# Expert tiles of 256 rows: gate and up weights as the stationary operand, copied and split per tile, and no turns behind the activation

## The chip, the cores and the metric

The kernel runs on one core of one Trainium2 chip. The metric is the device time of one execution in microseconds (us). A core has TensorE (PE; its weight loads are listed as PEld), VectorE (DVE), ScalarE (ACT), GpSimd (POOL) and SyncE (SP, here a queue of DMAs), which run side by side and meet at semaphores.

## The reference, cut to what matters

```python
# x: 16 sequences of 256 tokens, 128 channels (4096 tokens)
mod = (silu(c) @ wmod).reshape(16, 6, 1, -1)      # shifts, scales, gates
h = layernorm(x) * (1 + ca) + sa
x = x + ga * attn(h)             # an RWKV-like recurrence over time, Wk Wv Wr Wo
h = layernorm(x) * (1 + cb) + sb
logits = h @ gate_w.T            # 8 experts, each token gets two of them
for e in range(8):               # F = 512
    y = silu(h @ w1[e].T) * (h @ w3[e].T)
    out = out + wte[:, e:e + 1] * (y @ w2[e].T)
x = x + gb * out
```

## The kernel before

The work falls into two phases. In the first, eight chunks of 512 tokens (`step(c)` on TensorE, ScalarE and VectorE, called by `front`) go through the first norm, the three projections, the recurrence as scans over time, the output projection, the second norm and the routing. For every token the routed row (128 channels, the number of its result row, its weight) is scattered to a DRAM table with a region for each expert (`rows_d`); POOL issues these scatters (L503), 16 for each pair of the first four chunks and 8 for each of the last four.

In the second phase the rows are read back as tiles, each of one expert only. `SURE` = 25 tiles are certain once four chunks are routed; a first table (`plan_sure`) names their rows and experts, a second table (`plan_rest`, `table2_ready`) the remaining ones. There are always NT = 71 tiles of 128 rows, as each expert's rows may end inside a tile; tiles without rows read dummy rows. The first tiles run among the work of the last chunk (`last_chunk` on VectorE, `turn_last`, `logits_last`, `ranks` on TensorE, `rows_last`, `likely_last` on ScalarE).

A tile `s` on TensorE (`tile_step`, L732): `gate_up` (L703) multiplies the turned rows by w1 and w3, where the rows, turned to channels on partitions, are the stationary operand and 512 weight columns the moving one. Precision is held by a split: X = xTh + xTl and w = w13h + w13, both halves in fp32r, and three products (high x high, high x low, low x high), so six matmuls of 512 columns. Then `turn_x` (L659) turns the rows of tile s+1, `turn_h` (L715) turns the activation of tile s-1 in four 128x128 pieces, and `down` (L723) multiplies that of tile s-2 by w2 in f32, four matmuls of two passes each. ScalarE does silu (L961) and weighs the result (L971), VectorE splits X (`take_x`, L1366 and L1368), multiplies silu and up (`hidden`, L1375) and copies the turned activation (`take_h`, L1381; ScalarE for the last 15, L966). POOL sends each tile's results to their result rows with an indirect DMA (`send`, L484), and SP reloads the tile buffer, a ring of 8, when that has landed. After that SP fetches the two result rows of every token chunk by chunk, and VectorE adds, gates and finishes them.

The weights of gate and up are split during the chunks: POOL loads the high halves (8 DMAs with a cast to fp32r, L466), ScalarE writes their negatives (`negate_high`, L920), POOL adds the full weights onto these by 8 accumulating DMAs (`add_low`, L474), which leaves the low halves.

In ScalarE's `step` the order around the change is: factors, rtop (L879, TensorE's next projection of r waits for it), inverse deviations (L816, L818), copy of x (`take_x1`, L821), rexp (L886), first norm (L834). VectorE's `norm2` (L1057) waits for the copy of x.

## Time and profile before

| | |
|---|---|
| median of 3 runs | 358.11 us (357.69 to 358.33) |
| the profiled execution | 357.81 us |
| its span, first to last instruction | 356.0 us |
| TensorE busy | 306.7 us (86%) |
| VectorE busy | 257.1 us (72%) |
| ScalarE busy | 185.7 us (52%) |
| GpSimd busy | 154.3 us (43%) |

The span in 40 slices of 8.9 us; a digit is the busy share in tenths, PEclk the granted clock of TensorE in tenths of full speed:

```profile
PE   8797777777697587989999999999999999999960
DVE  5699978989899988667666666665666666577761
ACT  4769799799974745353333333333333333555530
POOL 2060001177777677755667333333333333333340
PEclk9989999899969559999999999999999999999996
```

The first 15 slices are the chunks, where VectorE is fullest; the rest are the tiles, where TensorE is. In rows of the timeline the columns are start, duration, engine, line, operation, output and inputs, count, and in brackets the idle time before it and who ended it. Instructions of TensorE overlap, so their pace is read from the distance of starts, not from durations.

### The profile page before, as it was taken

The numbers are of one execution on the slowest core, as the hardware profiler recorded it, in microseconds if no ns is written. First come the engines' busy times: TensorE is split into PE (matmuls) and PEld (weight loads), VectorE is DVE, ScalarE is ACT, GpSimd is POOL, SyncE is SP. The second block draws the span as 40 slices with busy tenths as digits, with TensorE's granted clock in tenths as the row PEclk, the third lists the DMA queues.
The fourth block names the chain that finished last, engine by engine and source line by source line (L and its number), as shares of the span: only waits on it lengthen the run. The fifth ranks groups of instructions, "written<-read, shape, count | busy, mean of one in ns | idle before, by whom it ended". The sixth has DMA issues, their size and how long they took to land.

```text
span 356.0 us, 7579 instructions
## 1 busy us (share of the span) xinstructions
PE 306.7 (86%) x1787; PEld 238.0 (67%) x1788; DVE 257.1 (72%) x763; ACT 185.7 (52%) x351; POOL 154.3 (43%) x186
## 2 busy tenths in 40 slices
PE   8797777777697587989999999999999999999960
PEld 4343433434364375768888888888888888888850
DVE  5699978989899988667666666665666666577761
ACT  4769799799974745353333333333333333555530
POOL 2060001177777677755667333333333333333340
PEclk9989999899969559999999999999999999999996
DMA  7789207341095132121333225111111121454941
GB/s 241 220 236 413 91 0 119 55 103 52 30 170 137 49 85 69 61 62 52 85 91 83 62 75 147 45 45 45 45 45 45 45 60 46 112 157 118 302 129 45
DMA packets 29913, 36.22 MB, mean 102 GB/s; under 512 B 4877, under 2 KB 21937, under 8 KB 29760
## 3 DMA queue, kind: packets, MB, share of 16 engines
q1 hardware_dynamic: 22560, 18.47, 19.9%
q0 software_dynamic: 6624, 16.86, 17.0%
q10 hardware_dynamic: 704, 0.60, 0.5%
q8 instruction: 11, 0.18, 0.2%
q14 instruction: 14, 0.11, 0.1%
HBM read 24.27 MB, written 12.09 MB: 102 GB/s over the span
## 4 chain that ended last, share of the span: by engine, by line
PE 55%; DVE 22%; ACT 10%; issue 8%; DMA 2%; DVEq 1%; POOL 1%; ACTq 0%; POOLq 0%; SPq 0%
PE bank L728 17%; PE bank L711 9%; PE bank L712 9%; PE bank L713 9%; PE bank L720 8%; DVE pmax L1102 3%; PE bank L661 2%; DVE arena L1119 2%; ACT hT L859 2%; DVE xn L1057 2%; DVE bn L1029 1%; DVE arena L1138 1%; DVE arena L1130 1%; ACT rtop L879 1%; DVE arena L1134 1%
## 5 line engine op out<-in xcount | busy, mean ns | idle before, releaser
L484 POOL DMA_INDIRECT choice_rows<-arena,X x71 | 70.1, 988 | 111.0 <-ACT arena L971 95.2
L728 PE MATMUL bank<-w,arena 128*128 x568 | 75.6, 276 | 1.9 <-DVE xTl L1368 1.0
L971 ACT ACTIVATE arena<-bank,X 128x128 f32<-128x128 f32 x71 | 26.2, 369 | 93.8 <-PE bank L728 93.8
L728 PEld LDWEIGHTS bank<-w,arena 128*128 128x128 f32 x568 | 69.1, 192 | 3.2 <-issue 3.1
L1366 DVE CAST xTh<-bank 128x128 fp32r<-128x128 f32 x71 | 20.7, 291 | 64.4 <-PE bank L661 63.3
L711 PE MATMUL bank<-w13h,xTh 128*128 x142 | 62.8, 442 | 1.1 <-DVE xTl L1368 1.1
L713 PE MATMUL bank<-w13h,xTl 128*128 x142 | 56.6, 398 | 0.0
L712 PE MATMUL bank<-w,xTh 128*128 x142 | 56.5, 398 | 0.0
L961 ACT ACTIVATE arena<-bank 128x512 f32<-128x512 f32 x71 | 42.4, 599 | 23.6 <-PE bank L713 23.6
L1375 DVE TENSOR_TENSOR arena<-arena,bank 128x512 f32<-128x512 f32 x71 | 48.2, 678 | 2.7 <-ACT arena L961 2.5
L720 PE MATMUL bank<-ident,arena 128*128 128x128 f32 x284 | 42.8, 273 | 2.3 <-DVE arena L1381 1.6
L556 PE MATMUL bank<-hT,wnow 128*128 128x512 f32 x48 | 28.6, 679 | 18.1 <-ACT hT L859 7.9
L503 POOL DMA_INDIRECT expert_rows<-hrow,slot x32 | 35.3, 1103 | 13.8 <-issue 13.8
L720 PEld LDWEIGHTS bank<-ident,arena 128*128 128x128 f32 x284 | 32.9, 140 | 9.4 <-issue 2.3
L1381 DVE COPY arena<-bank 128x512 f32<-128x512 f32 x56 | 38.2, 683 | 0.0
L503 POOL DMA_INDIRECT expert_rows<-hrow,slot_last x32 | 31.0, 969 | 9.6 <-issue 9.4
L713 PEld LDWEIGHTS bank<-w13h,xTl 128*128 128x128 f32 x142 | 26.9, 190 | 6.6
L711 PEld LDWEIGHTS bank<-w13h,xTh 128*128 128x128 f32 x142 | 27.2, 192 | 4.6 <-issue 1.5
L712 PEld LDWEIGHTS bank<-w,xTh 128*128 128x128 f32 x142 | 27.2, 192 | 3.2
L557 PE MATMUL bank<-hT,wprev 128*128 128x512 f32 x48 | 27.1, 649 | 0.0
L556 PEld LDWEIGHTS bank<-hT,wnow 128*128 128x128 f32 x48 | 7.9, 199 | 28.0 <-ACT rtop L879 9.1
L474 POOL DMA_DIRECT2D w<-in_w x8 | 7.3, 1259 | 36.7 <-ACT w L920 36.7
(186 smaller groups left out, 459.0 us busy)
## 6 DMA issues: line engine op xcount, KB each, us to landing
X<-expert_rows SPq DMA_DIRECT2D x71, 65.0 KB, 1.9
w13h<-in_w POOLq DMA_DIRECT2D x8, 512.0 KB, 13.5
w<-in_w POOLq DMA_DIRECT2D x8, 512.0 KB, 8.0
hrow<-choice_rows SPq DMA_DIRECT2D x7, 512.0 KB, 4.1
w<-in_w SPq DMA_DIRECT2D x1, 2048.0 KB, 11.0
out<-xs SPq DMA_DIRECT2D x7, 256.0 KB, 5.0
choice_rows<-arena,X POOLq DMA_INDIRECT x71, 2.5
expert_rows<-padrow SPq DMA_DIRECT2D x16, 65.0 KB, 4.0
```

The source lines that it names most:

```text
L484: pool.indirect_dma_start(y_d, bass.IndirectOffsetOnAxis(ap=X[b][:, C:C + 1].bitcast(U32), axis=0), yy[b][:], None, bounds_check=2 * TOKEN ...
L503: pool.indirect_dma_start(rows_d, bass.IndirectOffsetOnAxis(ap=places[:, g, t:t + 1].bitcast(U32), axis=0), hrow[:, q % 2, t // TILES, g, ...
L556: pe.matmul(seq2(dst[:]), wnow[:, n, :], hT[:, buf, :, 1:], start=True, stop=False)
L557: pe.matmul(seq2(dst[:]), wprev[:, n, :], hT[:, buf, :, 0:T], start=False, stop=True).then_inc(S(done), 1)
L711: pe.matmul(dst[b % 2][:], xh, wh, start=True, stop=False)
L712: pe.matmul(dst[b % 2][:], xh, wl, start=False, stop=False)
L713: pe.matmul(dst[b % 2][:], xl, wh, start=False, stop=True).then_inc(S(done), 1)
L720: m = pe.transpose(pHt[:, k * P:(k + 1) * P], hh[b % 2][:, k * P:(k + 1) * P], ident[:])
L728: m = pe.matmul(pY, hhT[b % 2][:, k * P:(k + 1) * P], w2[:, bass.ds(off + k * P, P)], start=k == 0, stop=k == FB - 1)
L961: act.activation(sg[b % 2][:], pGate[b % 2][:], ACT.Silu).then_inc(S("silu_ready"), 1)
L1375: dve.tensor_tensor(hh[b % 2][:], sg[b % 2][:], pUp[b % 2][:], ALU.mult).then_inc(S("h_ready"), 1)
L1381: dve.tensor_copy(hhT[b % 2][:], pHt[:]).then_inc(S("hT_done"), 1)
```

## The change

Tiles have 256 rows (`TP`), NT becomes 39, SURE 9, and each tile buffer `X` holds two rows per partition. The weights of gate and up become the stationary operand: for every tile ScalarE copies the expert's 2 x 512 weight columns with a rounding to fp32r (`high_weights`, buffer `wh`), VectorE subtracts these from the full weights (`low_weights`, buffer `wl`), both double-buffered and made two tiles ahead. The turned rows of the tile, 256 columns, are the moving operand, so the products come out with the hidden units on partitions, and `down` takes them as they are: `turn_h`, `take_h` and the bank pHt fall away. The tile runs in two halves of 256 hidden units, each with its own gate and up bank. ScalarE now makes the high half of X (`high_x`), VectorE the low half (`low_x`). The full weights come by two SP loads behind w2; the split in the chunks (`negate_high`, `add_low`, POOL's loads) is gone.

Moved besides: rtop of ScalarE's `step` behind the copy of x; VectorE's wait for its copy of the logits from the end of a step to behind the statistics of the next; in the last chunk's work `turn_last` to tile 0, `logits_last` to tile 1, the last `ranks` to tile 2, the plan of the second table to tiles 3 and 4 and its output to tile 6; POOL does the last two scatter rounds with three sends at fixed places between (`SENDS`), each send being two DMAs.

```diff
-NT = (2 * TOKENS + E * (P - 1)) // P
+NT = (2 * TOKENS + E * (TP - 1)) // TP
-HEAD = 2 * RING
+HEAD = RING
...
+            sp.dma_start(w13[:, 0:E * F], w1_d).then_inc(S("w13_loaded"), 16)
+            sp.dma_start(w13[:, E * F:], w3_d).then_inc(S("w13_loaded"), 16)
...
-                pool.indirect_dma_start(
-                    y_d, bass.IndirectOffsetOnAxis(ap=X[b][:, C:C + 1].bitcast(U32), axis=0), yy[b][:], None,
-                    bounds_check=2 * TOKENS - 1, oob_is_err=False).then_inc(S(f"y_landed{b}"), 16)
-
+                for k in range(HALVES):
+                    pool.indirect_dma_start(
+                        y_d, bass.IndirectOffsetOnAxis(ap=X[b][:, k, C:C + 1].bitcast(U32), axis=0), yy[b][:, k, :], None,
+                        bounds_check=2 * TOKENS - 1, oob_is_err=False).then_inc(S(f"y_landed{b}"), 16)
+
+            SENDS = {(ROUNDS - 2, TILES - 1): 0, (ROUNDS - 1, TILES): 1, (ROUNDS - 1, TILES + 2): 2}
...
-            def gate_up(j, b, off, first=False):
-                pe.wait_ge(S("xT_ready"), j + 1)
+
+            def gate_up(j, b, h, first=False):
+                if h == 0:
+                    pe.wait_ge(S("xT_ready"), j + 1)
+                    pe.wait_ge(S("wl_ready"), j + 1)
                 if not first:
-                    pe.wait_ge(S("h_ready"), j - 1)
+                    pe.wait_ge(S("h_ready"), j * 2 + (h - 1))
 
                 xh, xl = xTh[b % 2][:].bitcast(F32R), xTl[b % 2][:].bitcast(F32R)
-                for dst, high, low, done in ((pGate, w1h, w1, "gate_ready"), (pUp, w3h, w3, "up_ready")):
-                    wh, wl = (t[:, bass.ds(off, F)].bitcast(F32R) for t in (high, low))
-                    pe.matmul(dst[b % 2][:], xh, wh, start=True, stop=False)
-                    pe.matmul(dst[b % 2][:], xh, wl, start=False, stop=False)
-                    pe.matmul(dst[b % 2][:], xl, wh, start=False, stop=True).then_inc(S(done), 1)
...
+                for g, dst, done in ((0, pGate[h], "gate_ready"), (1, pUp[h], "up_ready")):
+                    for n in range(FB // HALVES):
+                        at = slice((h * (FB // HALVES) + n) * P, (h * (FB // HALVES) + n + 1) * P)
+                        high, low = wh[b % 2][:, g, at].bitcast(F32R), wl[b % 2][:, g, at].bitcast(F32R)
+                        to = dst[:, n * TP:(n + 1) * TP]
+                        pe.matmul(to, high, xh, start=True, stop=False)
+                        pe.matmul(to, high, xl, start=False, stop=False)
+                        m = pe.matmul(to, low, xh, start=False, stop=True)
+                    m.then_inc(S(done), 1)
 
             def down(j, b, off, first=False):
-                pe.wait_ge(S("hT_done"), j + 1)
-                if not first:
+                pe.wait_ge(S("h_ready"), j * 2 + 2)
+                if first:
+                    pe.wait_ge(S("logits_read"), NCH - 1)
+                else:
                     pe.wait_ge(S("y_ready"), j)
...
+                for t in range(HALVES):
+                    for k in range(FB):
+                        m = pe.matmul(pY[:, t * C:(t + 1) * C], hT2[b % 2][:, k, t * P:(t + 1) * P],
+                                      w2[:, bass.ds(off + k * P, P)], start=k == 0, stop=k == FB - 1)
                 m.then_inc(S("down_ready"), 1)
...
                 if has:
                     factors(c, buf, 1)
-                    act.wait_ge(S("r_ready"), c + 1)
-                    act.activation(rtop[:], pR[:], ACT.Relu, bias=rfloor[:, 0:1]).then_inc(S("rtop_ready"), 1)
                 if has2 or not is0:
                     inv_std(c + 3, c + 2 if has2 else None, None if is0 else c - 1)
                 if not is0:
                     take_x1(c - 1)
                 if has:
+                    act.wait_ge(S("r_ready"), c + 1)
+                    act.activation(rtop[:], pR[:], ACT.Relu, bias=rfloor[:, 0:1]).then_inc(S("rtop_ready"), 1)
...
+            def high_weights(j, b, first=False):
+                if not first:
+                    act.wait_ge(S("up_ready"), (j - 1) * 2)
+                off = expert_of(act, j)
+                act.activation(wh[b % 2][:].bitcast(F32R), w13_of[:, :, bass.ds(off, F)], ACT.Copy).then_inc(S("wh_ready"), 1)
...
+                if not flat or s + 2 < NT:
+                    high_weights(s + 2, b)
+                if not flat or s >= 1:
+                    weigh(s - 1, (b - 1) % RING)
...
+            def low_weights(j, b):
+                dve.wait_ge(S("wh_ready"), j + 1)
+                off = expert_of(dve, j)
+                dve.tensor_tensor(wl[b % 2][:].bitcast(F32R), w13_of[:, :, bass.ds(off, F)], wh[b % 2][:], ALU.subtract)\
+                    .then_inc(S("wl_ready"), 1)
...
+            low_weights(0, 0)
+            low_x(0, 0)
+            count_rows(cnts[:, 1, :], ROUNDS - 2)
+            dve.wait_ge(S("logits_read"), NCH - 1)
             go = router(ROUNDS - 2)
```

On TensorE a tile step is now: first half of gate and up of tile s, turn of the rows of tile s+1, second half, down of tile s-1. On ScalarE: silu of the first half, high X of s+1, silu of the second half, high weights of s+2, weighing of s-1. On VectorE: product of the first half, low X of s+1, product of the second half, low weights of s+2.

## Rows read from the trace of the kernel before

**Rows 1.** Windows: stretch, length, busy time (count) per engine, granted clock, DMA share, GB/s.
```profile
120.00:130.00 10.00, 6.70 (x29) 4.85 (x30) 9.05 (x30) 5.86 (x12) 6.97 (x9) 0.50 0.21 55
...
200.00:220.00 20.00, 20.00 (x135) 17.76 (x134) 12.50 (x28) 6.78 (x14) 6.85 (x7) 1.00 0.33 93
```

**Rows 2.** Timeline near the end of the steady stretch, TensorE: one tile and the next.
```profile
335.59 0.47 PE L711 MATMUL bank<-w13h,xTh 128*128 x1
...
336.14 0.39 PE L713 MATMUL bank<-w13h,xTl 128*128 x1
...
336.37 0.40 PE L711 MATMUL bank<-w13h,xTh 128*128 x1
336.37 0.19 PEld L712 LDWEIGHTS bank<-w,xTh 128*128 128x128 f32 x1
...
337.18 0.60 PE L720 MATMUL bank<-ident,arena 128*128 128x128 f32 x4
...
337.62 1.06 PE L728 MATMUL bank<-w,arena 128*128 x8
...
338.43 0.48 PE L711 MATMUL bank<-w13h,xTh 128*128 x1
```

**Rows 3.** Timeline in the chunks: two weight loads of f32 matmuls of 512 columns in a row.
```profile
60.49 0.19 PEld L557 LDWEIGHTS bank<-hT,wprev 128*128 128x128 f32 x1 [0.24 <-issue]
...
60.92 0.19 PEld L557 LDWEIGHTS bank<-hT,wprev 128*128 128x128 f32 x1 [0.24 <-issue]
```

**Rows 4.** Timeline in the chunks: rtop, and norm2 waiting for the copy of x or not.
```profile
89.28 0.67 ACT L879 ACTIVATE rtop<-bank,rfloor 128x512 f32<-128x512 f32 x1
...
91.11 0.99 DVE L1057 TENSOR_SCALAR xn<-xs,mv,rstd 128x128 f32 x3 [0.47 <-ACT xs L821]
...
108.15 1.09 DVE L1057 TENSOR_SCALAR xn<-xs,mv,rstd 128x128 f32<-128x128 f32 x4
```

**Rows 5.** The view of the waits: engine, line, waited for whom, total us, times, longest.
```profile
DVE xn L1057 <- ACT xs L821: 2.6, 6, 0.5
```

**Rows 6.** Groups by line and form: shapes, count, busy us, mean ns, idle before.
```profile
L1375 DVE TENSOR_TENSOR arena<-arena,bank 128x512 f32<-128x512 f32 x71 | 48.2, 678 | 2.7 <-ACT arena L961 2.5 <-PE bank L713 0.2
...
L961 ACT ACTIVATE arena<-bank 128x512 f32<-128x512 f32 x71 | 42.4, 599 | 23.6 <-PE bank L713 23.6
...
L971 ACT ACTIVATE arena<-bank,X 128x128 f32<-128x128 f32 x71 | 26.2, 369 | 93.8 <-PE bank L728 93.8
...
L920 ACT ACTIVATE w<-w13h x8 | 8.0, 1051 | 0.0
...
L1354 DVE TENSOR_TENSOR wog<-wproj,hrow 128x768 f32<-128x768 f32 x2 | 1.9, 940 | 0.0
```

**Rows 7.** Timeline at the start of the tiles (ScalarE, TensorE, VectorE).
```profile
128.82 1.03 ACT L913 ACTIVATE hrow<-bank 128x1024 f32<-128x1024 f32 x1 [0.69 <-PE bank L633]
...
131.16 0.77 PE L711 MATMUL bank<-w13h,xTh 128*128 x1
131.73 0.63 PE L712 MATMUL bank<-w,xTh 128*128 x1
132.16 0.63 PE L713 MATMUL bank<-w13h,xTl 128*128 x1
...
133.75 0.19 DVE L1166 TENSOR_TENSOR hots<-hot 128x32 bf16<-128x32 f32 x1
```

**Rows 8.** Timeline of GpSimd, one scatter out of 64.
```profile
105.54 0.96 POOL L503 DMA_INDIRECT expert_rows<-hrow,slot  x1 [0.30 <-issue]
```

**Rows 9.** DMA issues: count, KB each, median us from issue to landing.
```profile
X<-expert_rows SPq DMA_DIRECT2D x71, 65.0 KB, 1.9
...
expert_rows<-hrow,slot POOLq DMA_INDIRECT x32, 2.4
```

**Rows 10.** Timeline at the end: the last weighing and the last send.
```profile
345.06 0.37 ACT L971 ACTIVATE arena<-bank,X 128x128 f32<-128x128 f32 x1 [1.48 <-PE bank L728]
346.28 0.98 POOL L484 DMA_INDIRECT choice_rows<-arena,X  x1 [0.66 <-issue]
```

More of the change, by code:

```diff
@@ L509, in _ @@
                     address(q + 2)
+            for j in range(len(SENDS), HEAD):
+                send(j, j % RING)
             with pool.Fori(HEAD // RING, NT // RING, 1) as i:
@@ L657, in loads, with turn_x @@
                 return 16 * (j // RING + 1)
-            def turn_x(j, b, u, dst=pXt):
+            def turn_x(j, b, u, first=False):
                 pe.wait_ge(S(f"tile_loaded{b}"), u)
-                pe.transpose(dst, X[b][:, 0:C], ident[:]).then_inc(S("tile_turned"), 1)
+                if not first:
+                    pe.wait_ge(S("xT_ready"), j)
+                for k in range(HALVES):
+                    m = pe.transpose(pXt[:, k * P:(k + 1) * P], X[b][:, k, 0:C], ident[:])
+                m.then_inc(S("tile_turned"), 1)
             def turn_last():
@@ L753, in tile_step @@
                 if flat and s == 1:
+                    logits_last()
+                if flat and s == (PLAN_AT + 5) // 2:
+                    plan_out(pBack, plan2, REST, "plan2_ready", "plan2_out")
+                if not flat or s < NT:
+                    gate_up(s, b, 1, first=flat and s < 1)
+                if flat and s == 0:
                     turn_last()
-                if flat and s == RANK_AT:
+                if flat and s == RANK_AT // 2:
                     ranks(ROUNDS - 1)
-                if flat and s == PLAN_AT + 5:
-                    plan_out(pBack, plan2, REST, "plan2_ready", "plan2_out")
-                if not flat or 0 <= s - 1 < NT:
-                    turn_h(s - 1, (b - 1) % RING, first=flat and s < 2)
-                if flat and s == 2:
-                    logits_last()
-                if not flat or s >= 2:
-                    if shared:
-                        pe.wait_ge(S("xT_ready"), s + 2)
-                    down(s - 2, (b - 2) % RING, offs[b - 2], first=flat and s < 3)
-            over = {n: pe.alloc_register(f"weights_{name}")
-                    for n, name in ((-2, "before_last"), (-1, "last"), (0, "next"))}
+                if not flat or s >= 1:
+                    down(s - 1, (b - 1) % RING, offs[b - 1], first=flat and s == 1)
+            over = {-1: pe.alloc_register("weights_last")}
             def ring_start():
@@ L793, in _ @@
             offs = ring_start()
-            for b in range(NT - FLAT_FROM + 2):
-                tile_step(FLAT_FROM + b, b, offs)
+            for s in range(FLAT_FROM, NT + 1):
+                if s % RING == 0 and s > FLAT_FROM:
+                    offs = {-1: offs[RING - 1]}
+                tile_step(s, s % RING, offs)
         @block.scalar
@@ L914, in step @@
                                    bc(til(pBack[:]), 1, 2), ACT.Copy).then_inc(S("rows_ready"), 1)
-            def negate_high(c):
-                act.wait_ge(S("high_loaded"), 16 * 2 * E * F // HIGH_COLS)
-                for n in range(2):
-                    off, size = split_at(c, n)
-                    act.activation(w13[:, bass.ds(off, size)].bitcast(F32R), w13h[:, bass.ds(off, size)], ACT.Copy, scale=-1.0)\
-                        .then_inc(S("negated"), 1)
             def likely(r):
@@ L992, in _ @@
                     tile_step(i * RING + (HEAD + b), b)
-            for s in range(FLAT_FROM, NT + 2):
+            for s in range(FLAT_FROM, NT + 1):
                 tile_step(s, s % RING)
@@ L1309, in step @@
                     stats1(c + 2)
+                if not is0 and not (isinstance(c, int) and c == 1):
+                    dve.wait_ge(S("logits_read"), c - 1)
                 go = router(r)
@@ L1434, in tile_step @@
                         finish(late)
-                if not flat or 1 <= s <= FLAT_FROM:
-                    take_h(s - 1, (b - 1) % RING, first=flat and s < 3)
-                if early:
-                    plan_rest((s - PLAN_AT) * 3 + 2)
+                if not flat or s < NT:
+                    hidden(s, b, 1, first=flat and s < 2)
+                if flat and s + 2 == SURE:
+                    dve.wait_ge(S("table2_ready"), 1)
+                if not flat or s + 2 < NT:
+                    low_weights(s + 2, b)
+                if flat and s < HEAD:
+                    last_chunk(2 * s + 1)
                 if late is not None and (s - FIRST_OUT) % 2 == 0:
@@ L1478, in _ @@
             go(STAGES)
[L1479 removed]
+            low_weights(1, 1)
             norm2(NCH - 1, lambda: None)
```

282 lines of the change are left out of this document (124 added, 158 removed).

## The prediction, made before the changed kernel ran

> **What bounds the kernel now.** I read the windows by stretch first, for the engine that never rests: from about 162 us to the last tile TensorE is busy the whole time at a granted clock of 1.00, while VectorE has 12.5 us of work in 20 and ScalarE 6.8 [rows 1]. Then the timeline of one tile, for the starts of its matmuls: tiles of 128 rows begin 2.84 us apart (335.59 and 338.43), without a gap [rows 2]. So the tile phase, 71 tiles, is TensorE's, some 202 us of a span of 356.0, and anything that frees another engine there is worth nothing. The tile's 2.84 us split by starts: six fp32r matmuls of 512 columns, 0.233 each (336.14 to 336.37; 1.40 in all, to 337.07), one turn of X 0.11, four turns behind the activation 0.44 (337.18 to 337.62), and the rest, 0.89, is the eight passes of the down projection, 0.111 each [rows 2].
> Before the tiles eight chunks of 512 tokens run at 14 to 16 us each, with VectorE nearly full. There the timeline shows the relay that matters: ScalarE does rtop (L879), then the two inverse-deviation steps, then the copy of x (L821), and VectorE sits idle 0.47 us until that copy [rows 4]; the view of the waits counts six such waits [rows 5]. The end of the span is a chain of transfers [rows 10].
>
> **The change, part by part.** All positions are on the clock of the profiled execution of before (span 356.0; the execution took 357.81, so 1.8 lies around it; the median of the runs is 358.11, 0.3 above).
> *Tiles.* 71 tiles of 128 rows (9,088) become 39 of 256 (9,984): 9.9% more rows, since each expert may pad up to 255. That alone would cost 7 old tiles, 20 us.
> *TensorE per new tile.* The turns behind the activation go: 8 times 0.11, or 0.88 per 256 rows. Down keeps 16 passes, 16 x 0.111 = 1.78; X is turned twice, 0.22. Gate and up become 24 fp32r matmuls of 256 columns, each with a weight load of its own, instead of 12 of 512: same columns, twice the loads. Their price c is the one number that before does not show. A 512-column fp32r matmul costs 0.233 while 512 columns at 2.4 GHz are 0.213: 0.020 on top. An f32 one streams 512 columns twice, 0.427, and costs 0.43, about 0.003 on top [rows 3]. If the 0.020 goes with columns, 256 of them cost 0.117; if it goes with the matmul or its load, 0.127. From below, a down pass has one load and 256 column cycles too and costs 0.111. From above nothing bounds it but an unhidden load, priced as a rival. I take 0.122, between the two readings of the nearest row. A tile then costs 24 x 0.122 + 1.78 + 0.22 = 4.93 us (4.66 at 0.111, 5.05 at 0.127), against 5.69 for two tiles of before.
> The row shows 0.233 for 512 fp32r columns. The Trainium skill (TensorE: Matmul & The Clock Gate, Back-to-back issue gap) has N/2.4 + 2.5 ns, thus 0.216 for 512 and 0.109 for 256. By that the tile would be 4.62 us; the row is already 17 ns beyond that rule, so I don't follow it.
> *Other engines, per 4.93 us.* VectorE: two products of 0.68, and by the slope between 0.68 at 512 and 0.94 at 768 columns the low half of X at 256 some 0.42 and the low weights at 1024 some 1.20: 3.0 us. ScalarE: two silu of 0.60, the high half of X between the 0.37 of 128 and the 0.60 of 512 columns, the high weights 1.05, two weighings of 0.37, in all 3.4, and a register load ahead of the weights (bounds 0 and 0.5) [rows 6]. GpSimd: two sends of 0.96 + 0.30 [rows 8]. All lie beside TensorE's work. In order of time: the high weights of tile s+2 wait until tile s's second half is through; behind them queues weigh(s-1), which has no input until down(s-1) ends 1.8 us later; the low weights end about 3 us ahead of need. If that cover went, each lost us per tile would cost 35.
> *Weights' preparation.* Sixteen POOL transfers and eight negating copies of 1.05 us on ScalarE leave the chunks; SP queues two 2 MB loads behind w2 instead, 70 us before their use. The negations sat where VectorE had its own work (the following lden ran late, its reader waited for L1107), so I cost their removal at nothing, bounds 0 and a gain of 1.
> *rtop behind the x copy.* The relay loses 0.67 us wherever VectorE waits for the copy. It waited six times [rows 5]; at 108.15 it did not wait and nothing is gained [rows 4]. PE's next projection starts 0.9 later, but its later matmuls waited for VectorE. With the wait for the logits copy moved behind the statistics I take 3.5 us (bounds 0 and 5).
> *Start of the tiles.* Now the first tile needs ScalarE's high weights after the hrow copy (128.82 + 1.03; high weights done 131.2), VectorE's low weights (132.5) and low X (133.0): gate starts at 133.1 instead of 131.16, six of its matmuls at the lower clock (granted 0.50 up to 130), where 512 columns take 0.43 (131.73 to 132.16) [rows 1, 7]. The last chunk's routing sits behind that on VectorE, and its hots, at 133.75 in before, come at 136.3; TensorE waits 1 us for them, 1.5 for the turned last chunk (second low weights ahead of norm2, a table load ahead of the first silu), 1 for the low half of tile 1, some 2 for the last ranks, now at tile 2. Walking the four queues through tiles 0 to 3 gives TensorE at the start of tile 4 at 160.1: 29 us for four tiles, 19.7 of them work. Bounds: 3 us less or 4 more.
> *Supply.* The sure tiles shrink to 9. Tile 9 needs the last scatters: round 4 from 146 to 156, round 5 from 159 with three double sends between, at 1.27 apiece until 174.6, landed 2.4 later, tile 9 loaded by 179.5 [rows 8, 9]. TensorE turns it at 181. It fits with 1.4 us to spare; the waits for the second table (ACT, DVE at tile 7) find it ready since tile 6.
> *Sum.* Tiles 4 to 38: 35 x 4.93 = 172.6, plus 0.1 for the plan: 332.8. The last down waits for weigh(37) (0.2 + 0.74) and takes 2.0: 335.7. Weigh 0.8, POOL's 0.85 (345.43 to 346.28) and one further send of 1.27: the last send starts at 338.6, against 346.28 in before, and from there to the end it is 9.7 as in before [rows 10]: 348.3. Less 3.5 in the chunks: span 344.8, execution 346.6, and with the 0.3 between execution and median 347, 3.1% under 358.11.
>
> **The rivals.**
> *Cheap matmuls (c = 0.111).* For: the down pass does just this in f32. Against: fp32r carried 0.020 that f32 did not. 39 x 24 x 0.011 = 10.3 less: 337.
> *The load comes into view.* This is the slower side. With 256 columns the load, about 0.107 by the pace of the down pass, is as long as the matmul, so there is no spare column time over it: if load and stream hinder each other all along, each matmul pays 0.020 for its stream and 0.020 for the late load, c = 0.147. Then + 39 x 24 x 0.025 = 23.4: 370. It decides from c = 0.134, where the sum reaches 358. If the load is not hidden at all, c = 0.22 and the time is 439. Against it: the load of 0.19 us at 336.37 runs beside its predecessor's stream, for fp32r too [rows 2], and f32 passes at 0.111 hide it at equal lengths.
> The fully exposed case is also what the Trainium skill's page TensorE: Matmul & The Clock Gate (What overlaps and what doesn't) would give, where a load overlaps only when its row group differs. The trace has whole-array loads under running matmuls, so it speaks against it.
> *Late supply or a longer start.* Tile 9 or the last chunk's routing comes late, since VectorE in tiles 2 to 5 carries the route, the plan and 3 us per tile. Every us adds one: 4 to 9 more, 351 to 356. For: a margin of 1.4 us and estimated queues.
> *The moved rtop gives nothing.* It is inside the first case: 350.5.
>
> **How the numbers follow.** Forecast (c 0.117 to 0.127 with gains and stalls about as summed, 341 to 353): 0.53. Cheap matmuls: 0.13. Late supply or start: 0.19, of which 0.04 falls at or beyond the time of before. Load in view: 0.15, of which 0.02 is near the break-even. The range runs from 337 (c = 0.111 with the rest as summed) to 358 (c = 0.127, +4.7, with the rtop gain absent, +3.5, and some stalls, +3). A measurement of this kernel can tell about 0.2% from no change. Faster: 0.53 + 0.13 + 0.15 (of late supply) = 0.81. What is left, 0.04 + 0.15, is near or beyond the time of before: same 0.03, slower 0.16.
>
> **What would show it.** Starts of the 256-column matmuls 0.117 to 0.127 apart, and tiles 4.93 apart with no idle time of TensorE from tile 4 on: right. Spacing of 0.14 or more: the load in view. Rows of TensorE idle before the X turn of tile 9, released by a DMA: supply. VectorE's norm2 no longer waiting for ScalarE's x copy, and the first gate at 129 to 130: the relay. The prediction is wrong if ScalarE or VectorE ends the waits of gate in the steady stretch, which would mean that register loads or the weight copies cost far more than their rows, or if the chunks take as long as before.

## The result, and the profile of the changed kernel

The changed kernel takes 346.48 us (median of four runs, 346.10 to 347.09), the kernel before 358.22 in the same comparison: a ratio of 0.967 (95% interval 0.9644 to 0.9695). The forecast was 347.0. The profiled execution took 346.13, with a span of 344.3.

The page of the changed kernel: busy times, and the row of TensorE over 40 slices of 8.6 us.

```profile
PE 295.7 (86%) x2076; PEld 249.3 (72%) x2077; DVE 248.1 (72%) x651; ACT 227.6 (66%) x421; POOL 163.4 (47%) x179
...
PE   8897896887768476979999999999999999999930
```

ScalarE went from 185.7 us of work to 227.6, and the number of matmuls from 1787 to 2076, yet the span is 11.7 us shorter. TensorE's row reads 9 from slice 19 to slice 38: the other engines' new work lies beside it.

The timeline of the steady stretch, TensorE (PEld is its weight load) and the two splits of the weights: a tile begins at 240.47 and the next at 245.35.

```profile
239.66 1.06 ACT L911 ACTIVATE wh<-w 128x1024 fp32r x1 [0.81 <-PE bank L706]
...
240.47 0.37 PE L704 MATMUL bank<-xTh,wh 128*128 128x256 f32 x1
...
240.79 0.29 PE L706 MATMUL bank<-xTh,wl 128*128 128x256 f32 x1
240.79 0.19 PEld L704 LDWEIGHTS bank<-xTh,wh 128*128 128x128 f32 x1
240.91 0.28 PE L704 MATMUL bank<-xTh,wh 128*128 128x256 f32 x1
...
241.56 1.23 DVE L1354 TENSOR_TENSOR wl<-w,wh 128x1024 fp32r<-128x1024 f32 x1 [1.85 <-ACT wh L911]
...
245.35 0.37 PE L704 MATMUL bank<-xTh,wh 128*128 128x256 f32 x1
```

The starts of the 256-column matmuls are 0.120 apart (240.79 to 240.91), the tiles 4.88. That answers to [rows 2], where 512 columns take 0.233 and a tile of 128 rows 2.84. The load of 0.19 us starts with the matmul before it and runs beside it, as it did there. The low weights start 0.84 us after the high ones end (239.66 + 1.06 to 241.56), for an instruction that only waits for them and reads its expert's offset into a register.

The windows view of the changed kernel from 200 to 300 us: busy us (and instructions) of PE, PEld, DVE, ACT and POOL, then the granted clock, the share of DMA and its GB/s:

```profile
200.00:300.00 100.00, 100.00 (x864) 100.00 (x863) 62.47 (x91) 66.77 (x124) 49.06 (x41) 1.00 0.26 75
```

TensorE has no idle time, VectorE 62 us of work in 100, ScalarE 67 (it had 6.8 in 20 in [rows 1]).

The start of the tiles, in answer to [rows 7], and the wait for the last ranks:

```profile
126.73 1.05 ACT L911 ACTIVATE wh<-w 128x1024 fp32r x1
...
129.01 1.22 DVE L1354 TENSOR_TENSOR wl<-w,wh 128x1024 fp32r<-128x1024 f32 x1 [2.75 <-issue]
...
130.82 0.36 PE L704 MATMUL bank<-xTh,wh 128*128 128x256 f32 x1 [2.53 <-DVE xTl L1360]
...
150.33 0.19 PE L572 MATMUL bank<-hots,before 128*128 128x32 bf16 x1 [2.03 <-DVE hots L1155]
...
150.59 2.04 PE L717 MATMUL bank<-w,arena 128*128 x16
```

The high weights end at 127.78, but the low ones start at 129.01: of the 2.75 us that VectorE is idle, 1.23 lie behind the end of what it waits for. The first gate comes at 130.82. The wait of 2.03 us is for `hots`, VectorE's marks of the chosen experts from which TensorE counts the ranks.

The last scatter, and the load of tile 9 that waits for it:

```profile
172.05 0.96 POOL L488 DMA_INDIRECT expert_rows<-hrow,slot_last  x1 [0.31 <-issue]
```
```profile
175.22 5.33 SPq L339 DMA_DIRECT2D X<-expert_rows  x4
...
178.62 0.38 PE L652 MATMUL bank<-ident,X 128*128 128x128 f32 x2
```

The load (the first of the four in that row) is issued 3.17 us behind the scatter. A load of 256 rows takes 2.1 us in the median, by the page of the profile, so the tile is there at about 177.3, and TensorE turns it at 178.62 without waiting: 1.3 us of margin.

What sets the last scatter is GpSimd itself. The first scatter of the last 32 starts at

```profile
122.70 0.98 POOL L488 DMA_INDIRECT expert_rows<-hrow,slot_last  x1
```

and from there to 172.05 GpSimd issues these 32 and the six DMAs of three sends one behind the other. Most start 1.27 us after the one before (0.96 of work and 0.30 between), some 1.5 to 2.1; its only longer idle time in this stretch is 0.71 us at 144.69. 37 steps of 1.27 are 47.0 of the 49.35 us.

The end, in answer to [rows 10]:

```profile
329.17 2.05 PE L717 MATMUL bank<-w,arena 128*128 x16 [0.91 <-ACT arena L953]
...
334.04 0.98 POOL L474 DMA_INDIRECT choice_rows<-arena,X  x1 [0.30 <-issue]
```

From the last send to the end of the span it is 10.3 us; in the kernel before it was 9.7.

**Where the 11.7 us come from.** The last chunk's copy of the logits is at 129.09 before and at 126.08 after: 3.0 us ahead of the tiles. (0.5 of these lie ahead of the first norm2, at 32.77 and 32.28, a start that differs between executions.) The rest, 8.7, is the tiles. By the measured prices: gate and up cost 39 x 24 x 0.120 = 112.3 us where they cost 71 x 6 x 0.233 = 99.3; down 39 x 16 x 0.111 = 69.3 where it cost 63.0; the turns of X 0.8 more; the turns behind the activation, 71 x 0.44 = 31.2, are gone. Together 11.1 less, where 8.7 were measured: the other 2.4 are lost at the start of the tiles, where the first gate now comes 4.7 us behind the copy of the logits instead of 2.1, and at the end. So the change pays 20 us in padding and narrower matmuls to be rid of 31 us of turns.

### The profile page after: what moved, and what is told of

The parts are those of the page before. It is cut to its first block, busy times and chain, and to the rows that moved or that the text cites. A ratio compares the mean times of both kernels' runs of the same rounds, so it can differ in the third digit from the quotient of the medians.

```text
span 344.3 us, 7407 instructions
## 1 busy us (share of the span) xinstructions
PE 295.7 (86%) x2076; PEld 249.3 (72%) x2077; DVE 248.1 (72%) x651; ACT 227.6 (66%) x421; POOL 163.4 (47%) x179
## 4 chain that ended last, share of the span: by engine, by line
PE 56%; DVE 20%; issue 8%; ACT 8%; DMA 5%; DVEq 1%; POOL 1%; ACTq 1%; SPq 0%; POOLq 0%
PE bank L717 19%; PE bank L704 10%; PE bank L705 10%; PE bank L706 10%; DVE pmax L1091 2%; PE bank L652 2%; DVE arena L1108 1%; DVE xn L1046 1%; DVE bn L1018 1%; DMA wproj<-in_wproj 1%; ACT hT L837 1%; ACT xs L799 1%; DMA hrow<-gate_scratch 1%; DVE arena L1127 1%; PE bank L598 1%
## 5 line engine op out<-in xcount | busy, mean ns | idle before, releaser
L474 POOL DMA_INDIRECT choice_rows<-arena,X x78 | 90.5, 1160 | 79.3 <-ACT arena L953 65.2
L704 PE MATMUL bank<-xTh,wh 128*128 128x256 f32 x312 | 95.2, 305 | 2.6 <-DVE xTl L1360 2.5
L1354 DVE TENSOR_TENSOR wl<-w,wh 128x1024 fp32r<-128x1024 f32 x39 | 47.8, 1226 | 60.7 <-ACT wh L911 50.7
L705 PE MATMUL bank<-xTl,wh 128*128 128x256 f32 x312 | 89.0, 285 | 0.0
L706 PE MATMUL bank<-xTh,wl 128*128 128x256 f32 x312 | 89.0, 285 | 0.0
L704 PEld LDWEIGHTS bank<-xTh,wh 128*128 128x128 f32 x312 | 59.8, 192 | 3.2 <-issue 2.8
L705 PEld LDWEIGHTS bank<-xTl,wh 128*128 128x128 f32 x312 | 60.1, 193 | 0.0
L911 ACT ACTIVATE wh<-w 128x1024 fp32r x39 | 41.2, 1057 | 28.6 <-PE bank L706 25.5
L706 PEld LDWEIGHTS bank<-xTh,wl 128*128 128x128 f32 x312 | 59.9, 192 | 0.0
L546 PE MATMUL bank<-hT,wprev 128*128 128x512 f32 x48 | 27.8, 664 | 0.0
L917 ACT ACTIVATE xTh<-bank 128x256 fp32r<-128x256 f32 x39 | 15.0, 384 | 11.0 <-PE bank L652 11.0
```

What stands on the lines that cost most here:

```text
L474: pool.indirect_dma_start(y_d, bass.IndirectOffsetOnAxis(ap=X[b][:, k, C:C + 1].bitcast(U32), axis=0), yy[b][:, k, :], None, bounds_check= ...
L546: pe.matmul(seq2(dst[:]), wprev[:, n, :], hT[:, buf, :, 0:T], start=False, stop=True).then_inc(S(done), 1)
L704: pe.matmul(to, high, xh, start=True, stop=False)
L705: pe.matmul(to, high, xl, start=False, stop=False)
L706: m = pe.matmul(to, low, xh, start=False, stop=True)
L911: act.activation(wh[b % 2][:].bitcast(F32R), w13_of[:, :, bass.ds(off, F)], ACT.Copy).then_inc(S("wh_ready"), 1)
```

## The experiments

Two theories stood: TensorE alone sets the tiles at 0.120 us a matmul, and the chunks' 3 us are the relay that rtop leaves. The rivals: the splits of the weights are close to being the bound, and the chunks gained by the preparation that left them. A third question grew out of the runs: how near tile 9's rows are.

**1. The turns put back.** Ahead of down, in tiles 7 to 38:

```diff
+                if turns:
+                    for k in range(FB):
+                        for t in range(HALVES):
+                            pe.transpose(pAttn[:, k * P:(k + 1) * P], hT2[b % 2][:, k, t * P:(t + 1) * P], ident[:])
                 for t in range(HALVES):
...
```

> The kernel after with eight 128x128 transposes of the hidden activation put back ahead of down in tiles 7 to 38, into a PSUM tile that nothing reads; the output is unchanged. Theory (TensorE sets the stretch; a transpose costs what down's matmuls do, 0.11 us): 0.88 us a tile, 32 tiles, 28 us more: about 374.5. Rival (the turns would lie under the preparation of the weights, which is what sets the tile): 350 or less. A turn of 0.06 us would give 361.

Measured: 375.56 us, a ratio of 1.0466 (1.0445 to 1.0486) to the kernel before. Timeline of the steady stretch:

```profile
226.94 1.03 PE L718 MATMUL bank<-ident,arena 128*128 128x128 f32 x8
...
232.69 1.04 PE L718 MATMUL bank<-ident,arena 128*128 128x128 f32 x8
```

Eight turns take 0.87 us and the tile 5.75 instead of 4.88. 32 tiles of these make 27.8 of the 29 us. With the turns, tiles of 256 rows are 17 us slower than the kernel before: their removal is the gain of the tile phase, and the other edits are its price.

**2. The third product left out.**

```diff
-                        pe.matmul(to, high, xl, start=False, stop=False)
-                        m = pe.matmul(to, low, xh, start=False, stop=True)
+                        m = pe.matmul(to, high, xl, start=False, stop=True)
```

> The kernel after without the third product of gate and up (low weights by high X): 16 matmuls of 256 columns a tile instead of 24; the part left out is that correction, so the output loses precision, and the low weights are still computed. Theory (TensorE alone sets the steady stretch, at 0.120 us a matmul): 8 x 0.120 = 0.96 us a tile, 39 tiles, 37 us less: about 309. Rival (ScalarE or VectorE follow close behind with their register loads, at some 3.7 to 4.4 us a tile, or tile 9 is not there in time): TensorE shows idle time again and the time stays at 315 to 330.

Measured: 321.22 us (0.8959, 0.8944 to 0.8975), 25 less than after instead of 37. The two downs that follow each other in the steady stretch, and the turn of tile 9:

```profile
243.26 1.95 PE L716 MATMUL bank<-w,arena 128*128 x16
...
247.19 1.95 PE L716 MATMUL bank<-w,arena 128*128 x16
```
```profile
182.03 0.69 PE L652 MATMUL bank<-ident,X 128*128 128x128 f32 x2 [2.68 <-DMA X<-expert_rows]
```

A tile takes 3.93 us, which is 4.88 less the eight matmuls, and TensorE is busy 99.7 of 100 us from 200 on. So ScalarE and VectorE could feed tiles that are a fifth shorter. What is missing is tiles 0 to 8: whatever TensorE saves there, tile 9's rows are not there sooner. In this execution, whose first norm2 starts 1.9 us later than in after, its last scatter starts 4.8 us later and tile 9 is turned at 182.03, 3.4 later. The granted clock is 0.83 from 180 to 190 us, and the next turn of X comes 5.2 us later instead of 3.9. 30 tiles x 0.95 are 28.5; less 3.4 and 1.3 that is 23.8, and the two spans differ by 23.6 (344.3 and 320.7). Theory and rival were each right in their own stretch.

**3. Half the columns.**

```diff
-                        pe.matmul(to, high, xh, start=True, stop=False)
+                        pe.matmul(to[:, 0:P], high, xh[:, 0:P], start=True, stop=False)
```

and likewise in the two other products.

> The kernel after with gate and up at 128 of the 256 columns of X (half of each tile's tokens is left out there), every weight load kept. Theory (the 128x128 load runs beside the matmuls but takes part of TensorE's time, so a matmul of 128 columns can't come below the 0.111 us at which down's follow each other): 24 x 0.009 = 0.2 us a tile, 338 us. Rival (the load is free and the time goes by the columns, 0.007 + 0.443 ns x 128 = 0.064 us): TensorE's tile shrinks by 1.35 us, 39 tiles, until another engine binds: 295 to 310, with the matmuls' starts 0.06 to 0.07 us apart.

Measured: 345.86 us (0.9645, 0.9624 to 0.9665), hardly less than after. Timeline of the steady stretch, and tile 9:

```profile
240.16 0.27 PE L706 MATMUL bank<-xTh,wl 128*128 128x128 f32 x1
240.27 0.28 PE L704 MATMUL bank<-xTh,wh 128*128 128x128 f32 x1
...
182.07 0.44 PE L652 MATMUL bank<-ident,X 128*128 128x128 f32 x2 [2.32 <-DMA X<-expert_rows]
```

The starts are 0.111 apart, the tiles 4.66. A line through 512 and 256 columns (0.233 and 0.120) gives 0.007 + 0.44 ns a column; at 128 that would be 0.064. The rows have 0.111, so these fp32r matmuls, each with a weight load of its own, do not come below 0.111 us, and at 256 columns they stand 0.009 above that. That it is the load which holds them there is the theory's reading; no run has such matmuls without it. The 6 us that 30 tiles gained were lost ahead of them and just behind tile 9: it is turned at 182.07, 3.4 later than in after, with 2.3 us of waiting for its rows, and the next turn of X comes 7.95 us behind it instead of 4.66. The windows show a granted clock of 0.66 from 180 to 190 us, where after has 1.00. They also show 0.50 from 130 to 140 us and 0.57 to 150, where after has 0.66 and 1.00, but that is ahead of tile 9 and ends in its wait.

The Trainium skill (TensorE: Matmul & The Clock Gate, Back-to-back issue gap) has N/2.4 + 2.5 ns for an isolated matmul, which gives 0.109 at 256 columns and 0.056 at 128, and about 0.081 at 128 for a stream in which each matmul has its load. The rows have 0.120 and 0.111, and the measurement decides.

**4. More work on ScalarE.**

```diff
+                if not isinstance(j, int) or j >= HEAD + 2:
+                    act.activation(spare[b % 2].bitcast(F32R), w13_of[:, :, bass.ds(off, F // 2)], ACT.Copy)
                 act.activation(wh[b % 2][:].bitcast(F32R), w13_of[:, :, bass.ds(off, F)], ACT.Copy).then_inc(S("wh_ready"), 1)
```

> The kernel after, with a further ScalarE copy of half the weights' width (512 of 1024 columns, about 0.6 us) ahead of every high weights from tile 10 on, into tiles that nothing reads; the output is unchanged. Theory (the cover of 3 us): weigh and the low weights come 0.6 us later and TensorE has no idle time, so 346.5, same. Rival (ScalarE or VectorE is close to being the bound, through their register loads): each of 29 tiles grows by up to 0.6 us, 350 to 364.

Measured: 347.01 us (0.9676, 0.9652 to 0.9699), within its interval of after. Windows view from 200 to 300 us:

```profile
200.00:300.00 100.00, 100.00 (x865) 100.00 (x864) 61.90 (x93) 72.80 (x143) 53.49 (x42) 1.00 0.26 76
```

ScalarE has 6 us more in 100 and TensorE still no gap. In after the low weights end at 242.79 (241.56 + 1.23), 2.56 us ahead of the gate at 245.35 that reads them, where the prediction had about 3. This run used 0.6 of that cover; how TensorE fares when all of it is used was not tried.

**5 and 6. rtop, in both directions.** In after it is put back; in before it alone is moved:

```diff
                 if has:
                     factors(c, buf, 1)
-                    act.wait_ge(S("r_ready"), c + 1)
-                    act.activation(rtop[:], pR[:], ACT.Relu, bias=rfloor[:, 0:1]).then_inc(S("rtop_ready"), 1)
...
                 if has:
+                    act.wait_ge(S("r_ready"), c + 1)
+                    act.activation(rtop[:], pR[:], ACT.Relu, bias=rfloor[:, 0:1]).then_inc(S("rtop_ready"), 1)
                     act.wait_ge(S("rtop_ready"), c + 1)
```

> The kernel after, with rtop on ScalarE put back ahead of the inverse deviations and the copy of x. Theory (the relay): VectorE's norm2 waits again for the copy of x, by 0.47 us and more in each middle chunk, the last chunk's copy of the logits comes 3 us later, and the kernel takes 349.5 us (between 348.5 and 350.0) against 346.5. Rival (the 3.0 us gained in the chunks come from the weights' preparation that left them, or from the moved wait for the logits copy): the time stays within 0.5 us of 346.5.

> The kernel before, with rtop alone moved behind the copy of x; nothing else of the change. Theory (the relay): 2.5 to 3.0 us less than before, 355.2 to 355.7, with norm2's waits for the copy of x gone or near 0.5 us. Rival (another part of the change brought the 3.0 us in the chunks): within 0.7 us of 358.2.

Measured: after with rtop put back 351.09 us (0.9788, 0.9765 to 0.9812), 4.6 more than after; its profiled execution took 353.76, the longest of six. Before with rtop moved 358.57 us (0.9994, 0.9970 to 1.0019): nothing; its profiled execution took 360.36. The same edit is worth 4.6 us in one kernel and none in the other, and neither theory had said so. The timeline of VectorE gives the chunks' length, from the first norm2 to the last chunk's copy of the logits. Before, and before with rtop moved:

```profile
32.77 1.11 DVE L1057 TENSOR_SCALAR xn<-xs,mv,rstd 128x128 f32<-128x128 f32 x4 [0.31 <-ACT xs L821]
...
129.09 0.18 DVE L1347 COPY LL<-bank 128x32 f32<-128x32 f32 x1
```
```profile
34.18 1.11 DVE L1057 TENSOR_SCALAR xn<-xs,mv,rstd 128x128 f32<-128x128 f32 x4
...
131.50 0.18 DVE L1347 COPY LL<-bank 128x32 f32<-128x32 f32 x1
```

After with rtop put back, and after:

```profile
35.10 1.12 DVE L1047 TENSOR_SCALAR xn<-xs,mv,rstd 128x128 f32<-128x128 f32 x4 [0.32 <-ACT xs L799]
...
130.52 0.18 DVE L1339 COPY LL<-bank 128x32 f32<-128x32 f32 x1
```
```profile
32.28 1.11 DVE L1046 TENSOR_SCALAR xn<-xs,mv,rstd 128x128 f32<-128x128 f32 x4
...
126.08 0.18 DVE L1338 COPY LL<-bank 128x32 f32<-128x32 f32 x1
```

Neither edit: 96.3. rtop alone: 97.3. The rest of the change without it, negations gone among it: 95.4. Both: 93.8 (93.1 in experiment 4, whose chunks are the same: such a length varies by 0.7, so that 96.3 and 95.4, or 96.3 and 97.3, are little apart). The relay itself shows in VectorE's waits between the first norm2 and the last copy of the logits: for the inverse deviations (L796) it waits 3.6 us, in four times, with rtop put back and 1.5, in three, in after; for the copy of x 2.2 and 1.4. The two gains don't add; rtop's needs the other. Why shows in a middle chunk of before with rtop moved (ScalarE and VectorE):

```profile
51.76 1.02 ACT L868 ACTIVATE h2T<-bank,mods 128x256 f32<-128x256 f32 x2 [1.37 <-PE bank L613]
...
52.67 2.00 ACT L920 ACTIVATE w<-w13h  x2
...
55.23 0.72 ACT L900 ACTIVATE gfac<-lden,logshift 128x512 f32<-128x512 f32 x1
...
56.05 0.69 DVE L1343 TENSOR_TENSOR yT<-arena,gfac 128x512 f32<-128x512 f32 x1 [1.53 <-ACT gfac L900]
```

rtop later makes TensorE's projections later and with them the turned norm2, so h2T starts at 51.76. The two negating copies (2.00 us) queue behind it, lden and gfac behind those, and VectorE waits 1.53 us for gfac: what norm2 won is given back. It has two such waits in the four chunks with negations, 3.0 us in all, and the other three kernels none. (In both TensorE waits for rtop, 0.40 and 0.15 us, and runs at full clock behind it, so that the clock does not explain them.) Between the same two points its waits for the inverse deviations and the copy of x fall from 3.7 us in before to 1.7: 2.0 won and 3.0 lost, and the length is 1.0 longer. The same chunk of before:

```profile
52.79 0.72 ACT L900 ACTIVATE gfac<-lden,logshift 128x512 f32<-128x512 f32 x1
...
53.62 0.69 DVE L1343 TENSOR_TENSOR yT<-arena,gfac 128x512 f32<-128x512 f32 x1
```

There gfac ends at 53.51, 0.1 ahead of the need: the negations cost nothing, but they had used up the slack. A run of before without the negations, with and without rtop moved, was not made; that they are rtop's partner is read from these waits.

The other part of the 4.6 us is further on. After with rtop put back, at tile 9:

```profile
186.29 0.44 PE L652 MATMUL bank<-ident,X 128*128 128x128 f32 x2 [2.42 <-DMA X<-expert_rows]
```

Its last scatter starts at 179.31, 7.3 us later than in after, though its chunks ended 4.4 later (2.8 of that is this execution's start). So in this execution 1.6 us are the chunks' and 2.4 are tile 9's: the margin of 1.3 us was used up.

**7. The wait for the copy of the logits put back** to the end of a chunk's step.

> The kernel after, with VectorE's wait for its own copy of the logits put back to the end of a chunk's step. Theory: the wait is for an instruction of the same engine that takes 0.18 us, so it costs 0 to 0.15 us a chunk and 0 to 1 us in all: 346.5 to 347.5. Rival (the relay gained less than the moved wait): 348 or more.

Measured: 346.74 us (0.9670, 0.9646 to 0.9693), and a chunks' length of 94.3. As the theory had it, it is worth nothing that can be measured.

**8. The high weights early.** ScalarE had 1.7 us of idle time in the last chunk, behind rexp:

```diff
+                if isinstance(c, int) and c == NCH - 1:
+                    act.wait_ge(S("table1_ready"), 1)
+                    act.wait_ge(S("w13_loaded"), 32)
+                    high_weights(0, 0, first=True)
```

and the high weights of tile 1 go ahead of likely(ROUNDS - 2).

> The kernel after with ScalarE's high weights of tile 0 moved into its idle 1.7 us of the last chunk's step, behind rexp, and those of tile 1 ahead of the exponential of the routing. Theory (the first gate waits for VectorE's low weights, which wait for ScalarE and a register load): VectorE's low weights start at once behind the copy of the logits, the first gate comes 2 to 2.5 us earlier and the kernel takes 344.0 to 344.7. Rival (TensorE is served earlier, but tile 9's rows are scattered no earlier): the gain is given back at tile 9 as a wait for the load of X, 345.5 to 346.5.

Measured: 348.94 us (0.9734, 0.9715 to 0.9753), 2.5 slower than after. The rows of VectorE, TensorE and GpSimd:

```profile
127.25 1.22 DVE L1355 TENSOR_TENSOR wl<-w,wh 128x1024 fp32r<-128x1024 f32 x1 [0.39 <-issue]
...
148.87 3.68 PE L717 MATMUL bank<-w,arena 128*128 x16
...
181.21 0.44 PE L652 MATMUL bank<-ident,X 128*128 128x128 f32 x2 [2.50 <-DMA X<-expert_rows]
```
```profile
125.25 0.98 POOL L488 DMA_INDIRECT expert_rows<-hrow,slot_last  x1
...
175.87 0.96 POOL L488 DMA_INDIRECT expert_rows<-hrow,slot_last  x1 [0.30 <-issue]
```

The mechanism works: the low weights start at 127.25 instead of 129.01, though this execution's copy of the logits is 0.6 later. Then TensorE waits 1.93 us for hots, as it does in after, and this time the down behind it takes 3.68 us instead of 2.04: the granted clock is 0.88 from 150 to 160, so part of that stretch ran at 1.2 GHz. By tile 7 the gain is gone (its X is turned at 168.45; after, at 168.52). And at tile 9 it waits 2.50 us, since the last scatter is 3.8 later than in after. 2.55 of these are there when GpSimd's string of DMAs begins, at 125.25 against 122.70; the rest are more steps of 1.6 to 2.1 us instead of 1.27. Why it begins later is open; the chunks' end accounts for 0.6.

**9. The last ranks behind down(1).**

```diff
-                if flat and s == RANK_AT // 2:
-                    ranks(ROUNDS - 1)
                 if not flat or s >= 1:
                     down(s - 1, (b - 1) % RING, offs[b - 1], first=flat and s == 1)
+                if flat and s == RANK_AT // 2:
+                    ranks(ROUNDS - 1)
```

> The kernel after with TensorE's last rank counts put behind the down of tile 1 instead of ahead of it, since TensorE waits 2.0 us there for VectorE's hots. Theory: down fills the wait, 1.7 us less, 344.8. Rival (the last round's positions, and with them the last scatters and the load of tile 9, come 1.6 us later while TensorE gets there earlier): a wait for the load of X at tile 9 of 1.5 to 3 us, 346 to 348.

Measured: 351.49 us (0.9804, 0.9785 to 0.9824), but with a spread from 347.51 to 352.02. The profile is of the fastest run. In it the wait for hots is gone, and TensorE waits at tile 9:

```profile
178.35 0.44 PE L652 MATMUL bank<-ident,X 128*128 128x128 f32 x2 [2.60 <-DMA X<-expert_rows]
```

The rival's wait, then: TensorE gets there 2.9 us earlier than in after, and the load is issued 1.0 later (176.22 against 175.22). Its reason is only in part the rival's: GpSimd hardly waits for positions (its longest idle time between 122 and 173 us is 0.57 us), and its last scatter, at 173.06 against 172.05, is late by steps of 1.6 to 2.1 us. Behind the wait the clock is lower and the next turn of X comes 6.5 us later instead of 4.9. That the other five runs took 3 to 4.5 us more is beyond what the rival priced, and no profile shows them: open.

**10. Early weights with one send fewer between the scatters.**

```diff
-            SENDS = {(ROUNDS - 2, TILES - 1): 0, (ROUNDS - 1, TILES): 1, (ROUNDS - 1, TILES + 2): 2}
+            SENDS = {(ROUNDS - 2, TILES - 1): 0, (ROUNDS - 1, TILES): 1}
```

> The kernel with the early high weights (348.9 us, with 2.5 us of waiting for the load of X at tile 9 and low clock behind it), and besides GpSimd's send of tile 2 moved from between the last scatters to behind them. Theory (what that kernel lost it lost to tile 9's rows): the last scatter comes 2.5 us earlier, the wait at tile 9 and the lower clock after it go, 344 (343 to 345.5). Rival (it lost its gain before tile 9, to the lower clock in tiles 0 to 3): 347 or more, with TensorE's idle time at tile 9 gone all the same.

Measured: 345.79 us (0.9647, 0.9634 to 0.9659): 3.1 less than experiment 8, 0.7 less than after, which the intervals don't tell apart. Tile 9:

```profile
177.70 0.44 PE L652 MATMUL bank<-ident,X 128*128 128x128 f32 x2 [0.34 <-DMA X<-expert_rows]
```

The last scatter starts at 171.50 instead of 175.87, and the wait falls from 2.50 to 0.34 us: what GpSimd issues ahead of the last scatter sets tile 9. Again the down of tile 1 ran partly at the lower clock (3.34 us), 1.4 us of what the time lacks of 344.

**11 and 12. All of it at once.** Experiments 8, 9 and 10 together, and the halves of the last two tiles (is_late) weighed and sent one by one, each from a PSUM bank of its own; then the same with the send of tile 1 moved behind the scatters too.

```diff
+                if is_late(j):
+                    act.wait_ge(S("down_half"), j - (NT - 2) + 1)
+                else:
+                    act.wait_ge(S("down_ready"), j + 1)
...
-            SENDS = {(ROUNDS - 2, TILES - 1): 0, (ROUNDS - 1, TILES): 1}
+            SENDS = {(ROUNDS - 2, TILES - 1): 0}
```

> Early high weights, the later send of tile 2, the last rank counts behind the down of tile 1, and at the end the two halves of tiles 37 and 38 weighed and sent one by one, from PSUM banks of their own, so that the last down waits for no weighing. Theory: tiles start 2 us earlier, 1.7 us of idle time is filled, the last send starts 1.3 to 1.6 us earlier; limited by the rows of tile 9: 341 (339.5 to 343). Rival (tile 9 sets the time whatever is done ahead of it): only the end gains, 344.5 to 347.5.

> The kernel with the early weights, the late rank counts and the split end, and in addition GpSimd's send of tile 1 moved behind the last scatters too, so that only the send of tile 0 stands between them. Theory (it waited 2.3 us for the load of X at tile 9, and its times spread from 343.7 to 348.6 us as that wait and the clock behind it fell): the last scatter comes 2.6 us earlier, the load of tile 9, which then follows the send of tile 1, 1.7 us earlier, and the time is 343 to 344.5 with a smaller spread. Rival (the spread is that of the clock in tiles 0 to 3, or tile 9 is held as long by the send of tile 1): 346 with the same spread.

Measured: 346.24 us (343.67 to 348.57) and 347.26 (344.01 to 347.80). Neither beats after by more than the measurement is uncertain; both first theories missed. The rival of the first, that only the end gains, holds: from the turn of tile 9 to the end of the span it is 164.4 us in the first and 164.2 in the second, where after has 165.7, and ahead of tile 9 nothing is gained that lasts. The second's profiled execution is its fastest, 3.2 us under its median (GpSimd and TensorE):

```profile
169.65 0.96 POOL L502 DMA_INDIRECT expert_rows<-hrow,slot_last  x1 [0.30 <-issue]
...
172.74 1.00 POOL L488 DMA_INDIRECT choice_rows<-arena,X  x1 [0.31 <-issue]
```
```profile
177.96 0.44 PE L666 MATMUL bank<-ident,X 128*128 128x128 f32 x2 [2.38 <-DMA X<-expert_rows]
```

The last scatter did come earlier: 169.65, against 172.71 in the first of the two. The load of tile 9 did not: 175.82 against 175.87. It goes into the buffer of tile 1, whose second send starts at 172.74, 3.08 ahead of the load; in the first of the two it was the last scatter, 3.16 ahead. Two conditions end together there, and in these two executions moving a DMA from one side to the other changes nothing. The spread of 4 to 5 us between runs of these two kernels stays open: the faster runs have the higher mean clock (0.948 and 0.953 for those under 345.2, 0.928 to 0.944 above), but where it fell in the others is not recorded.

## Why the prediction was right, and where it was not

**What bounds the tiles: right.** From tile 9 on TensorE, and it alone; experiments 1, 2 and 4 show it from three sides.

**The matmul, c: right.** 0.120 where 0.122 was taken, between the two readings of the row: the 0.020 goes in part with the columns and in part with the matmul. Experiment 3 adds that 128 columns cost 0.111, which is the price of the cheap case; 256 columns stand 0.009 above it. The load did not come into view (0.147). The tile is 4.88 instead of 4.93, and 35 tiles 1.7 us less.

**The chunks: right in the sum, wrong in the terms.** rtop 3.5 and the negations' removal 0 (at most 1) were added as if each stood alone; measured, both together are 3.0 in the profile (2.5 by the chunks' length), rtop alone is nothing, the rest of the change alone 0.9, little more than such a length varies. The step that failed is "the following lden ran late, its reader waited for L1107": that is true only while rtop stands in front, and then with 0.1 us to spare. With rtop moved the negations hold up gfac, by 1.53 us. And what should show the relay, norm2 no longer waiting for the copy of x, was not right either: it still waits 0.47 us in three chunks; what shrank most is the wait for the inverse deviations ahead of it, from 3.6 us to 1.5. That the sum came out so near is in part luck: the one term was too large by itself, and the other, put at nothing, is what it needs.

**The first gate: late.** Forecast at 129.6 (133.1 less 3.5), measured at 130.82. The prediction gave ScalarE's high weights a register load (0 to 0.5 us) and VectorE's low weights none; 1.23 us passed between the high weights' end and their start. Experiment 8, where the high weights were long done, has 0.4 us of idle time there. That the register load is the whole of it is likely and not shown.

**The start of the tiles: right by offsetting misses.** From the copy of the logits to the start of tile 4 the prediction had 31.0, and it was 31.2. Inside it the lower clock lasted longer than assumed (starts 0.21 apart from 131.97 to 136.76, where six matmuls had been taken), and the waits for the first ranks and the turned last chunk were 0.6 and 0.5 us instead of 1 and 1.5.

**Supply: right, and the tightest place.** The margin was forecast at 1.4 us and is 1.3; both sides of it came some 1.2 us later than forecast (the load landed at 177.3 instead of 176.0, the turn at 178.6 instead of 177.5, when the 3.5 us of the chunks are taken off the forecast). Experiments 2, 3, 5, 8, 9, 11 and 12 all wait 2.3 to 2.7 us there. What the prediction did not draw from it is that making tiles 0 to 8 cheaper on TensorE gains next to nothing: what counts ahead of tile 9 is when GpSimd is through with its string of DMAs, as experiment 10 shows.

**Waits for gate in the steady stretch: right.** The low weights start 0.84 us behind the high ones, and the cover, 2.56 us instead of about 3, takes it.

**The end: 0.6 too short.** 10.3 us instead of 9.7 behind the last send.

The profiled execution was forecast at 346.6 and took 346.13: 0.5 more in the chunks, 0.2 to tile 4 and 0.6 at the end stand against 1.7 us of cheaper tiles.

## What to carry to other kernels

Two edits that touch the same relay are to be costed together: walk the queue once with both in place, since a copy that is free in one order is on the path in the other. And when a stage has a supply deadline in its middle (here tile 9's rows), measure the margin, and find the engine that sets the deadline (here GpSimd, which issues DMAs without a pause), before making anything ahead of it faster; in six kernels here what TensorE gained ahead of it ended as a wait. Before narrowing a matmul, find its floor: here 256 columns cost 0.120 us and 128 cost 0.111.

## What the runs showed of the hardware that was not expected

- The instructions whose address comes from a register, read behind their wait, start late. VectorE's low weights began 0.84 us after their releaser in the steady stretch and 1.23 at the start of the tiles; its product, with fixed addresses, begins 0.17 after ScalarE's silu (239.02). ScalarE's high weights start 0.81 us behind the matmul that releases them, its silu 0.33. No run changes the addressing alone, so that this is the cause is not shown.
- The same idle time of TensorE does not always cost the clock. At the last ranks it waited 2.03 us in after, and the down behind took 2.04 us at full clock; it waited 1.93 in experiment 8, and the down took 3.68. The profiled execution of after is the exception: in experiments 1, 4, 5, 7, 8 and 10 TensorE waits 1.89 to 1.94 us there, and the down takes 3.01 to 3.68. At tile 9 it is the other way round: behind waits of 2.3 to 2.7 us the next tile is as fast as ever in experiments 5, 8, 11 and 12, and 1.3 to 3.3 us longer in 2, 3 and 9. A stall of this length can double its price, and the profile of before can't tell which.
- Work left out need not show in the time: with half the columns the tiles from 9 on are 6 us shorter and the kernel 0.6. TensorE was granted 0.66 of its clock from 180 to 190 us behind the wait at tile 9, and 0.50 to 0.57 from 130 to 150; whether the work left out lowered the clock is not shown.
